# First batch's norm, up, down and key scores tile by tile, first top-k in three sets, and the ring of gathered rows in halves

**Profile.** One profiled execution on the slowest core, in us unless ns is written; L12 is line 12 of the kernel. 1 busy time (PEld: TensorE's weight loads), 2 busy tenths in 40 slices (PEclk: granted clock), 3 DMA queues, 4 the chain that ended last, 5 costly groups with the idle time before them and its releaser, 6 DMA issues.

```text
span 740.2 us, 9900 instructions
## 1 busy us (share of the span) xinstructions
PE 546.3 (74%) x2563; PEld 320.7 (43%) x2563; DVE 557.9 (75%) x2637; ACT 271.5 (37%) x723; POOL 512.1 (69%) x523
## 2 busy tenths in 40 slices
PE   4710767499656767898766898894667998799986
PEld 3510446334445345336544332583434323564652
DVE  2587987889748998987479999775999434687671
ACT  3400214365332222563411366441122465224332
POOL 5177777777777777777777777777777777777200
PEclk9955869799887788999968899995885999889999
DMA  8167555555765555555865555567555555555200
GB/s 278 50 177 218 170 172 156 151 150 157 214 205 175 152 158 157 149 151 162 208 199 169 158 151 152 157 198 217 164 169 157 158 155 157 155 173 154 61 15 15
DMA packets 43883, 117.40 MB, mean 159 GB/s; under 512 B 10479, under 2 KB 17775, under 8 KB 43410
## 3 DMA queue, kind: packets, MB, share of 16 engines
q0 software_dynamic: 32768, 100.70, 47.2%
q1 hardware_dynamic: 10662, 15.88, 7.3%
q10 hardware_dynamic: 396, 0.20, 0.1%
HBM read 113.52 MB, written 3.01 MB: 157 GB/s over the span
## 4 chain that ended last, share of the span: by engine, by line
POOL 57%; issue 20%; DVE 11%; PE 7%; DMA 4%; ACT 1%; POOLq 0%; SPq 0%; DVEq 0%; ACTq 0%
POOL rows L557 57%; DMA rows<-experts_table,idx 3%; DVE nmax L1254 2%; DVE hot L1221 2%; PE experts L856 1%; PE turn L592 1%; DVE acc L1246 1%; DMA bup<-w_bup 1%; PE turn L771 1%; DVE nwide L1263 1%; PE outs L801 1%; PE turn L577 1%; DVE topi L1134 0%; PE turn L603 0%; PE turn L727 0%
## 5 line engine op out<-in xcount | busy, mean ns | idle before, releaser
L557 POOL DMA_INDIRECT rows<-experts_table,idx x512 | 501.3, 979 | 172.3 <-issue 153.5
L1221 DVE CUSTOM_DVE_ANT_0 hot<-rows,h 128x128 f32<-128x128 f32 x512 | 114.5, 288 | 113.6 <-DMA rows<-experts_table,idx 113.3
L856 PE MATMUL experts<-rows,diag 128*128 128x256 f32 x512 | 159.2, 465 | 45.5 <-ACT diag L1070 44.9
L856 PEld LDWEIGHTS experts<-rows,diag 128*128 128x128 f32 x512 | 115.2, 235 | 85.0 <-ACT diag L1070 46.4
L1027 ACT ACTIVATE probs<-turn 128x512 f32<-128x512 f32 x176 | 94.4, 593 | 58.6 <-PE turn L771 28.6
L1064 ACT ACTIVATE zt<-za 128x8 f32<-128x8 f32 x64 | 13.4, 209 | 241.2 <-DVE za L1225 241.2
L1246 DVE SCALAR_TENSOR_TENSOR acc<-rows,zs,acc 128x256 f32<-128x256 f32 x240 | 100.4, 479 | 0.7 <-DVE zs L1231 0.3
L1070 ACT ACTIVATE diag<-ident,zs 128x128 f32<-128x128 f32 x256 | 81.6, 392 | 48.6 <-DVE zs L1231 48.4
L706 PE MATMUL turn<-stackk,stackq 125*128 125x256 bf16 x256 | 46.9, 304 | 61.8 <-DVE nmax L1254 29.4
L1254 DVE TENSOR_REDUCE nmax<-turn 128x2 f32<-128x512 f32 x128 | 81.4, 683 | 2.2 <-PE turn L706 2.2
L790 PE MATMUL outs<-probs,v 128*32 128x512 f32 x256 | 63.2, 604 | 5.6 <-ACT probs L1027 5.1
(11 more groups left out here) (157 smaller groups left out, 687.8 us busy)
## 6 DMA issues: line engine op xcount, KB each, us to landing
rows<-experts_table,idx POOLq DMA_INDIRECT x512
stackq<-scratchq SPq DMA_DIRECT2D x12, 384.0 KB
scratchq<-parts SPq DMA_DIRECT2D x4, 384.0 KB
stackk<-scratchk SPq DMA_DIRECT2D x12, 96.0 KB
xnext<-x SPq DMA_DIRECT2D x4, 256.0 KB, 2.9
wup<-w_wup SPq DMA_DIRECT2D x1, 1024.0 KB, 4.8
xres<-x SPq DMA_DIRECT2D x4, 256.0 KB
y<-gate SPq DMA_DIRECT2D x3, 256.0 KB, 2.5
```

Of the source, the lines that this page charges most:

```text
L557: nc.gpsimd.indirect_dma_start(rows[:, slot, c, :], None, tab, bass.IndirectOffsetOnAxis(ap=idx[:, b % 2, t, TOP * h + c:TOP * h + c + 1], ...
L856: ins = mm(experts[:, s // FH, :], diag[:, g % 2, k, :], rows[:, g % RING, k, PRIV:ROW], start=(s % FH == 0 and k == 0), stop=(s % FH == F ...
L1221: ins = v.tensor_tensor_reduce(out=zjunk[:, k, :], in0=rows[:, slot, k, 0:PRIV], in1=h2[:, b % 2, t, :], scale=1.0, scalar=0.0, op0=ALU.mu ...
```

**Starting point.**

| | before |
|---|---|
| median of 3 runs (lowest, highest) | 744.73 us (741.36, 744.75) |
| profiled execution: time, span of its trace | 741.97 us, 740.2 us |
| mean granted TensorE clock, of full speed | 0.864 |
| busy: TensorE matmul, VectorE, ScalarE, GpSimd | 546.3, 557.9, 271.5, 512.1 us |
| chain that ended last, by engine | GpSimd 57%, issue 20%, VectorE 11%, TensorE 7%, DMA 4%, ScalarE 1% |
| gathers (GpSimd, L557) | 512, busy 501.3 us |

**Task.**

```python
h = silu(xn @ W_up.T + b_up) @ W_down.T + b_down        # (4, 256, 128), over 1024 hidden columns
q = (h @ W_q.T).reshape(b, t, 2, 8, 64)                 # two halves, 8 heads
sim = einsum('pbthn,hkpn->pbthk', q, keys)              # against 45 keys
scores, idx = top_k(sim, 8)
all_scores = sx[..., :, None] + sy[..., None, :]        # 64 pairs for a head
sc, pk = top_k(all_scores, 8)
indices = take_along_axis(ix * 45 + iy, pk)             # 8 rows for a token and head
z = silu(einsum('btd,bthkd->bthk', h, down_embed[indices]) * softmax(sc))
g = einsum('bthk,bthkd->btd', z, up_embed[indices])
```

**Change tried.**

- Sizes: the ring `rows` has eight slots of four rows instead of four of eight. A group takes two; the first half is added up by VectorE, the second by TensorE (before it was the other way round), and each slot is freed by the engine that adds it up.
- First batch: norm, up, down and the key scores are made for one tile of 128 tokens and then for the other, with the tile's `x` loaded by itself. The product of query and key weights (fold) stands first, in two halves. Later batches keep the whole batch, as call 1 (and up 4 to 7).
- Loads: identity and bias, keys and query weights, first half of the up weights, and then second half, down weights and the rest.
- The first tile's top-k has three sets: one head, two, five. Its lookups use the integer indices, without copies to float.
- The dot products wait for each half of a group by itself, and for the softmax weights only behind the dot products.
- Last batch: the second tile's row maxima of the second attention are applied in two halves of the lanes (`lanes_of`).
- All four lists have new orders.

```diff
@@ -53,15 +53,15 @@
 FH, TOP, NK, KD = 8, 8, 45, 64
 NH = FH // 2
 ROW = PRIV + D
-FIRST_HEADS = 2
+FIRST_HEADS = 3
 GROUPS = TT * FH
-ON_PE = 4
-RING, PROBS, BANKS = 4, 4, 5
+HALF = TOP // 2
+RING, PROBS, BANKS = 8, 4, 5
 FACTORS = 4
 
 
-HEAD_SETS = [(0, 0, FH), (1, 0, FH), (0, 0, FIRST_HEADS), (0, FIRST_HEADS, FH)]
-TOPS = [(b, n) for b in range(B) for n in ((2, 3, 1) if b == 0 else (0, 1))]
+HEAD_SETS = [(0, 0, FH), (1, 0, FH), (0, 0, 1), (0, 1, FIRST_HEADS), (0, FIRST_HEADS, FH)]
+TOPS = [(b, n) for b in range(B) for n in ((2, 3, 4, 1) if b == 0 else (0, 1))]
...
 PE_PLAN = """
-    norm0:0.0 up:0.0 up:0.1 up:0.2 fold:0.0 up:0.3 down:0.0 sim:0.0 sim:0.1 qkv0:0.0 keep:0.0 add:0.0 max0:0.0 max0:0.1 add:0.1
...
+    fold:0.0 norm0:0.0 up:0.0 up:0.1 up:0.2 up:0.3 fold:0.1 norm0:0.1 down:0.0 sim:0.0 up:0.4 up:0.5 up:0.6 up:0.7 qkv0:0.0
...
 DVE_PLAN = """
-    norm0:0.0 hs:0.0 hs:0.1 hs:0.2 hs:0.3 topv:0.2 topi:0.2 topp:0.2 topl:0.2 topv:0.3 topw:0.2 topi:0.3 topp:0.3 topl:0.3
-    dots:0.0 split0:0.0 zs:0.0 topw:0.3 acc:0.0 topv:0.1 topi:0.1 dots:0.1 topp:0.1 zs:0.1 topl:0.1 acc:0.1 dots:0.2 max0:0.0
...
-    dots:0.63 over1:2.1 zs:0.63 acc:0.63 max1:3.0 max1:3.1 max1:3.2 max1:3.3 mix:3.1 res0:3.1 lift1:3.0 fin1:2.0 norm1:3.1
-    round1:3.0 round1:3.1 over1:3.0 out1:3.0 max1:3.4 max1:3.5 max1:3.6 max1:3.7 max1:3.8 max1:3.9 max1:3.10 max1:3.11 out1:3.1
-    nm1:3.0 fin1:3.0 lift1:3.1 over1:3.1 fin1:3.1
+    norm0:0.0 norm0:0.1 hs:0.0 hs:0.1 hs:0.2 hs:0.3 topv:0.2 topi:0.2 hs:0.4 topp:0.2 hs:0.5 topl:0.2 hs:0.6 topv:0.3 topw:0.2
+    hs:0.7 topi:0.3 topp:0.3 topl:0.3 topv:0.4 topw:0.3 topi:0.4 topp:0.4 dots:0.0 topl:0.4 zs:0.0 topv:0.1 acc:0.0 dots:0.1
...
+    lift1:2.1 out1:2.0 dots:0.62 norm1:3.0 zs:0.62 over1:2.0 acc:0.62 dots:0.63 zs:0.63 acc:0.63 mix:3.1 res0:3.1 over1:2.1
+    norm1:3.1 max1:3.0 max1:3.1 max1:3.2 max1:3.3 fin1:2.0 lift1:3.0 round1:3.0 round1:3.1 max1:3.4 max1:3.5 max1:3.6 max1:3.7
+    out1:3.0 nm1:3.0 max1:3.8 max1:3.9 max1:3.10 lift1:3.1 max1:3.11 nm1:3.1 out1:3.1 lift1:3.2 over1:3.0 fin1:3.0 over1:3.1
+    fin1:3.1
 """
...
+def lanes_of(b, n):
+
+
+    if n == 0:
+        return 0, slice(0, P), QUADS[1]
+    if b < B - 1:
+        return 1, slice(0, P), UNITS[1]
+    return 1, slice(P // 2 * (n - 1), P // 2 * n), QUADS[1] * (n + 1)
...
+def first_tiles(b, n):
+    return slice(n, n + 1) if b == 0 else slice(0, TT)
...
+def first_columns(b, n):
+    at = first_tiles(b, n)
+    return slice(P * at.start, P * at.stop)
...
+def half_at(g, half):
+
+    n = 2 * g + half
+    return n % RING, n // RING, divmod(n - RING, 2) if n >= RING else None
...
-        rows = sb("rows", [P, RING, TOP, ROW])
+        rows = sb("rows", [P, RING, HALF, ROW])
...
-        loads = [(ups_in, [(ident, consts["ident"]), (wup, w["wup"]), (bup, w["bup"])]),
-                 (sims_in, [(wdown, w["wdown"]), (bdown, w["bdown"]), (wqf, w["wqf"]), (keys, w["keys"]),
+        loads = [(start_in, [(ident, consts["ident"]), (bup, w["bup"])]),
+                 (folds_in, [(keys, w["keys"]), (wqf, w["wqf"])]),
+                 (ups_in, [(wup[:, :, 0:CROSS // 2], w["wup"][:, :, 0:CROSS // 2])]),
+                 (sims_in, [(wup[:, :, CROSS // 2:CROSS], w["wup"][:, :, CROSS // 2:CROSS]), (wdown, w["wdown"]), (bdown, w["bdown"]),
                             (iota8, consts["iota8"])]),
...
             def load_x(b, _):
-                if b >= 1:
-                    sp.wait_ge(xn0_ready, b)
-                sp.dma_start(full(xnext), tokens(x, b)).then_inc(x_in, 16)
-
-            def load_weights(_, n):
+                if b == 0:
+                    sp.dma_start(xnext[:, 0, :], x[0, 0:P, :]).then_inc(x0_in, 16)
+                    load_tiles(0)
+                    sp.dma_start(xnext[:, 1, :], x[0, P:S, :]).then_inc(x_in, 16)
+                else:
+                    sp.wait_ge(xn0_ready, b + 1)
+                    sp.dma_start(full(xnext), tokens(x, b)).then_inc(x_in, 16)
+
+            def load_tiles(n):
                 arrived, tiles = loads[n]
                 for tile, src in tiles:
                     dst = tile if isinstance(tile, bass.AP) else full(tile)
                     sp.dma_start(dst, src).then_inc(arrived, 16)
+
+            def load_weights(_, n):
+                for k in (1, 2) if n == 0 else (n + 2,):
+                    load_tiles(k)
...
-                t, h, slot = s // FH, s % FH, g % RING
+                t, h = s // FH, s % FH
                 for n, (bb, k) in enumerate(TOPS):
                     if bb == b and HEAD_SETS[k][:2] == (t, h):
                         pool.wait_ge(topk_done, n + 1)
-                if g >= RING:
-                    pool.wait_ge(up_done, g - RING + 1)
-                    pool.wait_ge(acc_done, g - RING + 1)
-                for c in range(TOP):
-                    nc.gpsimd.indirect_dma_start(
-                        rows[:, slot, c, :], None, tab,
-                        bass.IndirectOffsetOnAxis(ap=idx[:, b % 2, t, TOP * h + c:TOP * h + c + 1], axis=0),
-                    ).then_inc(gathered[slot], 16)
+                for half in range(2):
+                    slot, _, earlier = half_at(g, half)
+                    if earlier:
+                        pool.wait_ge((acc_done, up_done)[earlier[1]], earlier[0] + 1)
+                    for c in range(HALF):
+                        at = TOP * h + HALF * half + c
+                        nc.gpsimd.indirect_dma_start(
+                            rows[:, slot, c, :], None, tab,
+                            bass.IndirectOffsetOnAxis(ap=idx[:, b % 2, t, at:at + 1], axis=0),
+                        ).then_inc(gathered[slot], 16)
 
...
+            def norm0(b, n):
                 if b == 0:
+                    pe.wait_ge(start_in, START_IN)
+                pe.wait_ge(xn0_ready, b + n + 1)
+                flip_tiles(bank("norm0", b + n), xn, full(ident), first_tiles(b, n)).then_inc(filled["norm0"], 1)
+
+            def up(b, j):
+                n, m = divmod(j, CB // 2)
+                at = first_columns(b, n)
+                if m == 0:
+                    pe.wait_ge(drained["norm0"], b + n + 1)
+                if b == 0 and j == 0:
                     pe.wait_ge(ups_in, UPS_IN)
-                pe.wait_ge(xn0_ready, b + 1)
-                flip_tiles(bank("norm0", b), xn, full(ident)).then_inc(filled["norm0"], 1)
-
-            def up(b, j):
-                if j == 0:
-                    pe.wait_ge(drained["norm0"], b + 1)
-                ps = bank("up", CB // 2 * b + j)
+                if b == 0 and j == CB // 4:
+                    pe.wait_ge(sims_in, SIMS_IN)
+                ps = bank("up", CB // 2 * b + j)[:, :].rearrange("p (a t) -> p a t", t=S)
                 for a in range(2):
                     for c in range(DC):
-                        ins = mm(ps[:, a * S:(a + 1) * S], wup[:, c, (2 * j + a) * P:(2 * j + a + 1) * P], xnT[:, c, :],
+                        ins = mm(ps[:, a, at], wup[:, c, (2 * m + a) * P:(2 * m + a + 1) * P], xnT[:, c, at],
                                  start=(c == 0), stop=(c == DC - 1))
                 ins.then_inc(filled["up"], 1)
 
-            def down(b, _):
-                if b == 0:
-                    pe.wait_ge(sims_in, SIMS_IN)
-                ps = bank("down", b)
+            def down(b, n):
+                at = first_columns(b, n)
+                ps = bank("down", b + n)
                 for cb in range(CB):
                     if cb % 2 == 0:
-                        pe.wait_ge(hs_ready, CB // 2 * b + cb // 2 + 1)
-                    ins = mm(ps[:, 0:S], wdown[:, cb, :], hs[:, cb, :], start=(cb == 0), stop=(cb == CB - 1))
+                        pe.wait_ge(hs_ready, CB // 2 * (b + n) + cb // 2 + 1)
+                    ins = mm(ps[:, at], wdown[:, cb, :], hs[:, cb, at], start=(cb == 0), stop=(cb == CB - 1))
                 ins.then_inc(filled["down"], 1)
 
-            def fold(_, n):
-                pe.wait_ge(sims_in, SIMS_IN)
-                banks = [bank("fold", 0), bank("fold", 1)]
-                for c in range(2 * NH):
-                    for par in range(2):
-                        r = slice(KD * par, KD * par + KD)
-                        ins = mm(banks[par][:, c * NK:(c + 1) * NK], wqf[r, c, :], keys[r, c, :], start=True, stop=True)
+            def fold(_, half):
+                pe.wait_ge(folds_in, FOLDS_IN)
+                banks = [bank("fold", 2 * half + par) for par in range(2)]
+                for h in range(NH):
+                    for par, ps in enumerate(banks):
+                        r, at = slice(KD * par, KD * par + KD), NH * half + h
+                        ins = mm(ps[:, h * NK:(h + 1) * NK], wqf[r, at, :], keys[r, at, :], start=True, stop=True)
                 ins.then_inc(filled["fold"], 2)
 
             def sim(b, t):
-                if t == 0:
-                    pe.wait_ge(drained["down"], b + 1)
                 if b == 0 and t == 0:
-                    pe.wait_ge(drained["fold"], 2)
```

(103 more changed lines are left out.)

268 lines of the change are left out of this document (137 added, 131 removed).

**Effect.** New time over old: 1.0035, so close to no change.

The changed kernel takes 745.66 us (median of 22 runs, 743.35 to 748.23) against 743.50 us before (22 runs): ratio 1.0035, 95% interval 1.0024 to 1.0046. It is slower by a third of a per cent, where about 12 us less were forecast. Its profiled execution took 745.31 us with a span of 743.5; before, 741.97 and 740.2.

| us | before | after | difference |
|---|---|---|---|
| start to first gather | 33.02 | 26.21 | -6.81 |
| first to last gather issued | 656.05 | 661.72 | +5.67 |
| last gather issued to end | 51.09 | 55.57 | +4.48 |
| span | 740.16 | 743.50 | +3.34 |

What follows compares the result with a forecast made beforehand. The prediction took GpSimd's stream of 512 gathers to bound the kernel. Head 8 us less, stream zero and tail 4 us less gave 744.7 - 8 - 4 = 732.7, so 733 us, range 727 to 740.

Steps and rivals of the forecast that it cites:

- The start: Head before the first gather: new load order, 128 columns and a smaller first lookup bring it near 25 us, gaining 8.
- The further 1 us forecast for the smaller first lookup: Head: looking up one head instead of two, with fewer casts, shortens the first lookup by another 1 us.
- The stream: First to last of 512 gathers, 1.28 us apart: gather count and ring depth stay, so the change is zero.
- The end: Tail behind the last gather: earlier dot products, later gating, maxima moved and lanes in halves save 4 us in all.
- The steps that were named: Tail: half the last group's eight dot products go earlier, 0.8 us; batch 2's gating comes later, about 2 us.
- The last 1.2 of the 4 us: Tail: the part of the 4 us saving credited to moving the maxima and putting lanes in halves.
- The rival that was named: Stream: slots held too long stall one group (10.3 us) in two of four batches, 753 us; slower given 0.04.

**Why the prediction was wrong.**

**The main cause of the outcome.** The start did gain 6.8 us, and two things that the change also brought took back 10.2: the stream of gathers grew by 5.7 us, mostly because VectorE's lookup comparisons moved by a quarter of a microsecond against the gathers, and the end behind the last gather grew by 4.5 us, because the new orders leave TensorE 7.3 us more work there (47.3 against 40.0 us busy). With the old orders, whole maxima and float lookups behind the new start, the kernel took 737.6 us, 0.9942 of the one before, with the first gather 5.2 us earlier and stream and end within 0.4 us of before: most of the start's forecast gain was real.

**The start (forecast 8 us less, measured 6.8).** Right in its mechanism, a little too large. Loads in a new order, 128 columns, and one head in the first lookup brought the first gather from 33.0 to 26.2 us. Up and down ended at 18.6 instead of 25.1 us. The further 1 us forecast for the smaller first lookup did not come: from VectorE's first top-k instruction to the first gather it took 5.6 us instead of 5.2 (20.63 to 26.21, 27.82 to 33.02), because stages of the second tile's up product stand between, one of them with a wait of 1.4 us. Two other kernels with the same start had their first gather at 27.5 us, so 5.5 to 6.8 us is what the start gained.

**The stream (forecast "Zero").** This is one step that failed. It was argued that the ring's depth is the same and no gather waits for another engine. That is true (the first gather aside, no gap exceeds 0.31 us in either kernel), but a gather can also take longer. The trace of the kernel before had it already: a median of 0.946 and a largest of 1.957 us. The sum took the 1.28 us between gathers as fixed; 18.0 us of the stream were stretches, and the change made them 23.7. Removing a copy of 0.23 us that is off the path cost about 4 us: with nothing but an unused copy put back, still with integer lookups, the kernel fell to 0.9981 and the stream to 656.2 us, that of before. The Trainium skill has the rule, in SBUF — State Buffer, section "Who interferes with whom": a VectorE instruction with two SBUF inputs contends with a GpSimd instruction that reads SBUF, and the order of issue decides who blocks. The traces agree for the gather (it reads its indices from SBUF): 0.95 us if it starts 0.13 us ahead of the comparison, 1.90 if it starts 0.14 us behind. They do not show the other half, a VectorE instruction that is blocked for the whole gather: the comparison took 1.23 us in both cases.

**The end (forecast 4 us less, measured 4.5 more).** The steps that were named came true: half of the last dot products made early, the gating moved, the last normalisation 3.2 us earlier against the last gather. (The last 1.2 of the 4 us, for the maxima moved and halved, had no row behind them.) What failed is the step from there to the end: it followed VectorE only and took for granted that an earlier normalisation ends earlier. Behind it TensorE is the limit. Batch 2's output product and the last batch's first scores, which before filled TensorE's wait for that normalisation, now stand behind its flip, and from flip to end it takes 39.5 us instead of 32.6 (743.50 - 703.96, 740.16 - 707.57).

The two parts of the new orders each lose time, and they add. With the last batch's first-tile projections ahead of the last group's products, as in the kernel before, the stretch behind the last gather was 51 us with old middle and old end, 57 with the old middle and the new end, 57 with the new middle and the old end, and 62 with both new. The changed kernel has both new but the last group's products ahead of those projections, which wins 6 us back (56). The new middle makes TensorE late (the last batch's first flip comes 4.1 us behind the last gather instead of 4.7 ahead), and the new end leaves it idle behind the last products (6.5 us, with old middle and with new, if those projections stand ahead). The clock has a share in this: with the old middle and the new end it was half of full speed for 6.8 us behind that idle time, about 2.5 of the 5.4 us. In the changed kernel itself it was at full speed from the last gather on. The maxima by halves of lanes are innocent: alone they left the end at 50.0 us and the time at 0.9944.

**The rival that was named** (a ring slot held too long, 753 us) did not happen; no gather waited longer than 0.3 us for a slot.

**Open.** Which move in the middle makes TensorE late was not tried alone. The traces show that batch 1's second scores went behind batch 3's first ones, that batch 2's second query products start at 640.4 instead of 630.0 us, and that in the 38 us before the last gather the granted clock was 0.87 instead of 0.94; whether the clock is a cause or follows from the idle time there is not shown. Of the 5.7 us in the stream about 1.2 lie beside other VectorE instructions. The largest part of these is beside the dot products, where the gathers lose 3.6 instead of 2.3 us; with the unused copy back they still lose 3.6, and why is not shown.

**What to carry to other kernels.**

When a stream of software-issued gathers is the path, compare the sum of their durations over the median in both traces, not only their waits; a short VectorE instruction taken out or put in can shift wide two-input instructions into or out of their starts, and here one of 0.23 us was worth 4 us. An earlier start of the last dependent stage is a gain only if the engine that limits the stretch behind it gets no more work there: count that engine's busy time from the last item of the stream to the end. And try a new start with the old orders first, since here it was 0.6% faster so than the kernel before.

**What the runs showed of the hardware.**

A gather that started 0.05 to 0.96 us into the wide comparison, a VectorE instruction of 1.22 us with two SBUF inputs, ended 0.82 us behind that instruction's end. This held in all 49 cases of the ten traces, to within 0.01 us and whatever the type (float at 178.01, integer at 177.20 us, above); such a gather took 1.09 to 2.00 us. Ten gathers that started 0.01 to 0.05 us ahead of the comparison took 0.94 to 0.95 us, and the comparison then took 1.23 to 1.25 us; so a gather is open to this only near its own start. The same 0.82 us stand behind smaller VectorE instructions that read two SBUF tensors (`parts<-hot,parts`: 40 of 40 gathers). Beside VectorE's maxima of scores, which read PSUM (`nmax<-turn`, 0.68 us), 540 gathers started early enough and none ended so.

The stretches summed over a kernel were 18 to 24 us, 2.4 to 3.2% of the time, and differed by up to 6 us between kernels that issue the same gathers.
